# Newton steps of the reciprocal square roots on GpSimd, copies of the value columns on ScalarE

### Which function is being tuned?

```python
xn = _layernorm(x)                       # (x - mean) / sqrt(var + 1e-5)
x = x + _L0_attn_ref(xn, ...) + _L0_ffn_ref(xn, ...)
xn = _layernorm(x)
x = x + _L1_attn_ref(xn, ...) + _L1_ffn_ref(xn, ...)

# in _L0_ffn_ref: product-key choice of 8 of 1024 experts per head, 8 heads
xn = xn * rsqrt(mean(xn * xn) + 1e-6) * norm_w
all_sc = s1[..., :, None] + s2[..., None, :]
fs, pk = top_k(all_sc, 8)

# in _L1_attn_ref: 16 heads of width 8; v = x @ wv are the value columns
o = einsum('hbqk,hbkd->hbqd', attn, v)
```

### What does the change do?

The first guess becomes one operation on VectorE, on half the variance; the twelve operations of the three Newton steps become a GpSimd function, run after the sums of unit 6 and ahead of the addition of unit 3. VectorE works unit 4 before it waits for the roots, instead of after l0_front. The copies of the value columns move to ScalarE, behind l1_out(q) and ahead of l0_simcopy(f), and VectorE waits for the last ones before it writes vnext again.

```diff
+            def inverse_roots(r, f, a_):
+                both = [n for n, b in enumerate((f, a_)) if b is not None]
+                kinds = slice(2 * both[0], 2 + both[-1])
+                c = Marks(pool, s.n_p, r * N_NP)
+                y, w, q = sc[:, kinds, :], sv[:, kinds, :], sq[:, kinds, :]
+                pool.wait_ge(s.n_var, r + 1)
+                for n in range(3):
+                    c.need(c.did(pool.tensor_tensor(q, y, y, ALU.mult)))
+                    c.need(c.did(pool.tensor_tensor(q, q, w, ALU.mult)))
+                    c.need(c.did(pool.tensor_tensor(q, c15[:, kinds, :], q, ALU.subtract)))
+                    ins = pool.tensor_tensor(y, q, y, ALU.mult)
+                    if n < 2:
+                        c.need(c.did(ins))
+                ins.then_inc(s.n_root, 1)
...
                     if u + GRING - 1 in POOL_SUMS:
                         sums(u + GRING - 1)
+                    if u == 3:
+                        inverse_roots(i + 1, f, a)
...
+            def l1_values(j, q):
+                act.wait_ge(s.l1_qkv, j * 2 + 2)
+                if q is not None:
+                    act.wait_ge(s.l1_pv, q * NH + NH)
+                vn = vnext[:].rearrange("p t (c e d) -> p (t c) e d", e=2, d=HD)
+                for e in range(2):
+                    ins = copy(vcols[:, :, e, (HD + 1) * e:(HD + 1) * e + HD], vn[:, :, e, :])
+                ins.then_inc(s.l1_vals, 1)
...
                 if q is not None:
                     l1_out(q)
+                if a is not None:
+                    l1_values(a, q)
                 if f is not None:
                     l0_simcopy(f)
...
-                c.need(c.did(v.tensor_single_scalar(y.bitcast(I32), w.bitcast(I32), 1, ALU.arith_shift_right)))
-                c.need(c.did(ts(y.bitcast(I32), y.bitcast(I32), -1.0, float(0x5F3759DF), ALU.mult, ALU.add)))
-                for _ in range(3):
-                    c.need(c.did(tt(q, y, y, ALU.mult)))
-                    c.need(c.did(stt(q, q, -0.5, w, ALU.mult, ALU.mult)))
-                    c.need(c.did(stt(y, q, 1.5, y, ALU.add, ALU.mult)))
+                ts(sc[:, kinds, :].bitcast(I32), sv[:, kinds, :].bitcast(I32), -0.5, float(0x5F3759DF - (1 << 22)), ALU.mult,
+                   ALU.add).then_inc(s.n_var, 1)
...
+            def roots(r):
+                v.wait_ge(s.n_root, r + 1)
...
                     norm_stats(cn, f, a)
+                units(4, 4)
+                if r is not None:
+                    roots(r)
                 if a is not None:
                     l0_up_2(a)
                 if f is not None:
                     l0_front(f)
-                units(4, 5)
+                units(5, 5)
...
                 if q is not None:
                     l1_norm(q, cq)
-                if a is not None:
-                    l1_values(a)
                 for h in range(NH):
```

More of the change, by code:

```diff
@@ L141, in build @@
         sq = sb("sq", [P, 3, TB])
+        c15 = sb("c15", [P, 3, TB])
         xr = sb("xr", [P, 2, TB, D])
@@ L243, in build @@
             "pe_setup", "act_setup", "dve_setup",
[1 row of a table removed]
+            "v_setup", "l0_tau", "l0_simcopy", "l0_sum", "l0_own", "n_v", "n_var", "n_p", "n_root", "q_v", "rows_back",
             "l0_v", "l0_norm", "l0_xrT_ps", "l0_xrT", "l0_qkv_ps", "l0_sim_ps", "l0_z", "l0_zmax",
@@ L280, in rounds @@
                 at(i)
-        N_L0V, N_NV, N_L1V, N_QV = 11, 14, 22, 1
+        N_L0V, N_NV, N_NP, N_L1V, N_QV = 11, 3, 11, 22, 1
         block = ctx.enter_context(nc.Block())
@@ L348, in _, with masks @@
             pool.dma_start(b2_sb[:], b2.rearrange("(o e) d -> o (e d)", o=1).broadcast_to([P, NE * D])).then_inc(s.loaded_w, 16)
-            def masks(i):
+            def inverse_roots(r, f, a_):
[12 more added lines that the diff above has]
+                ins.then_inc(s.n_root, 1)
+            def masks(i, f, a):
                 def sums(u):
@@ L380, in masks @@
                     pool.tensor_tensor(coef[:, t, :], coef[:, t, :], m[:, u % RING, :], ALU.add).then_inc(s.l0_coef, 1)
-            masks(0)
-            with pool.Fori(1, B) as i:
-                masks(i)
+            inverse_roots(0, 0, None)
+            masks(0, 1, None)
+            with pool.Fori(1, B - 1) as i:
+                masks(i, i + 1, i - 1)
+            masks(B - 1, None, B - 2)
+            inverse_roots(B + 1, None, B - 1)
             pool.wait_ge(s.zeroed, 16 * NZ)
@@ L968, in _ @@
             v.memset(split[:], 0.0)
+            v.memset(c15[:], 1.5)
             v.memset(nmp[:], 0.0).then_inc(s.l1_x2, 1)
@@ L1004, in norm_stats @@
                 c.need(c.did(ins))
-                ins = ts(sv[:, 1 + lo:1 + hi, :], mv[:, lo:hi, :, 1], 1.0, 1e-5, ALU.mult, ALU.add)
+                ins = ts(sv[:, 1 + lo:1 + hi, :], mv[:, lo:hi, :, 1], 0.5, 0.5e-5, ALU.mult, ALU.add)
                 if f is not None:
-                    ins = ts(sv[:, 0, :], mv[:, 0, :, 1], 1.0 + 1e-6, 1e-11, ALU.mult, ALU.add)
+                    ins = ts(sv[:, 0, :], mv[:, 0, :, 1], 0.5 * (1.0 + 1e-6), 0.5e-11, ALU.mult, ALU.add)
                 c.need(c.did(ins))
                 kinds = slice(2 * lo, 1 + hi)
-                y, w = sc[:, kinds, :], sv[:, kinds, :]
-                q = sq[:, kinds, :]
-                c.need(c.did(v.tensor_single_scalar(y.bitcast(I32), w.bitcast(I32), 1, ALU.arith_shift_right)))
-                c.need(c.did(ts(y.bitcast(I32), y.bitcast(I32), -1.0, float(0x5F3759DF), ALU.mult, ALU.add)))
-                for _ in range(3):
-                    c.need(c.did(tt(q, y, y, ALU.mult)))
-                    c.need(c.did(stt(q, q, -0.5, w, ALU.mult, ALU.mult)))
-                    c.need(c.did(stt(y, q, 1.5, y, ALU.add, ALU.mult)))
+                ts(sc[:, kinds, :].bitcast(I32), sv[:, kinds, :].bitcast(I32), -0.5, float(0x5F3759DF - (1 << 22)), ALU.mult,
+                   ALU.add).then_inc(s.n_var, 1)
             def l0_front(i):
@@ L1134, in l1_front @@
                     a = c.did(tt(rb[:].rearrange("p (c e) -> p c e", e=2), src, bc(sinv[:, t], 2, 2), ALU.mult))
+                    if t == 0:
+                        since(v, s.l1_vals, j, 1, 1)
                     c.did(cp(vnext[:, t, :], bank[1 + t][:, 256:384]))
@@ L1196, in l1_norm @@
                    bc(r, 3, HD), ALU.mult).then_inc(s.l1_o, 1)
[L1198 to L1203, removed]
             def l1_out(j):
```

### Where does the old version spend its time?

One profiled execution on the slowest core, in us unless ns is written; L12 is line 12 of the kernel. 1 busy time (PEld: TensorE's weight loads), 2 busy tenths in 40 slices (PEclk: granted clock), 3 DMA queues, 4 the chain that ended last, 5 costly groups with the idle time before them and its releaser, 6 DMA issues. The chain is left out here.

```text
span 1730.0 us, 23056 instructions
## 1 busy us (share of the span) xinstructions
PE 1198.8 (69%) x6472; PEld 733.3 (42%) x6473; DVE 1483.1 (86%) x3296; ACT 492.9 (28%) x1205; POOL 1087.9 (63%) x540
## 2 busy tenths in 40 slices
PE   2425367686887776776667686767676767788897
PEld 2214243444453343534344443444343434353686
DVE  2889999999999999999999999999999999843254
ACT  1202214151324232232314151414232232322343
POOL 1588666667576666666656657576666666707276
PEclk9656568686767686777868686868686777776898
DMA  9000000000000000000000000000000000011232
GB/s 327 1 0 3 1 4 1 7 1 3 3 3 3 3 3 3 3 3 3 0 6 0 3 3 3 3 3 3 3 3 3 3 3 4 4 52 52 33 48 33
DMA packets 33632, 27.65 MB, mean 16 GB/s; under 512 B 3968, under 2 KB 30112, under 8 KB 33472
## 3 DMA queue, kind: packets, MB, share of 16 engines
q0 software_dynamic: 8464, 12.08, 2.9%
q1 hardware_dynamic: 22848, 13.33, 2.8%
q10 hardware_dynamic: 2288, 1.85, 0.4%
HBM read 16.22 MB, written 11.48 MB: 16 GB/s over the span
## 5 line engine op out<-in xcount | busy, mean ns | idle before, releaser
L380 POOL TENSOR_TENSOR coef<-coef,m 128x1024 f32<-128x1024 f32 x208 | 556.2, 2674 | 367.0 <-DVE m L1107 364.2
L362 POOL TENSOR_TENSOR g<-sims 128x1024 f32<-128x1024 f32 x208 | 429.8, 2073 | 146.4 <-ACT sims L780 99.1
L1107 DVE SCALAR_TENSOR_TENSOR m<-g,tau 128x1024 f32<-128x1024 f32 x224 | 425.1, 1921 | 7.5 <-POOL coef L380 6.9
L479 PE MATMUL bank<-mask_q,ident_b 128*128 128x256 bf16 x256 | 96.6, 377 | 163.0 <-DVE smax L1178 130.6
L519 PE MATMUL bank<-pT,vaug 128*32 128x256 f32 x512 | 173.8, 424 | 35.4 <-ACT pT L892 35.4
L892 ACT ACTIVATE pT<-bank 128x384 f32<-128x384 f32 x256 | 123.2, 487 | 200.2 <-PE bank L507 200.0
L479 PEld LDWEIGHTS bank<-mask_q,ident_b 128*128 128x128 bf16 x256 | 27.3, 107 | 231.2 <-DVE smax L1178 170.5
L547 PE MATMUL bank<-cst,xr 128*128 128x128 f32 x64 | 17.9, 435 | 141.7 <-DVE xr L1023 140.9
L1177 DVE TENSOR_REDUCE smax<-bank 128x1 f32<-128x256 f32 x256 | 105.9, 414 | 10.4 <-PE bank L481 3.6
L520 PE MATMUL bank<-pT,vaug 128*32 128x128 f32 x512 | 105.8, 291 | 0.0
L480 PE MATMUL bank<-KT,QT 48*128 48x256 bf16 x256 | 95.4, 373 | 0.0
(11 more groups left out here) (202 smaller groups left out, 2793.7 us busy)
## 6 DMA issues: line engine op xcount, KB each, us to landing
w_sb<-in_L_ffn_w POOLq DMA_DIRECT2D x2, 2048.0 KB, 18.9
xs<-xsorted SPq DMA_DIRECT2D x39, 65.0 KB
xsorted<-hid POOLq DMA_DIRECT2D x5, 455.0 KB, 8.9
xn1rows<-xn SPq DMA_DIRECT2D x16, 128.0 KB, 1.8
out_dram<-xall SPq DMA_DIRECT2D x16, 128.0 KB, 1.8
xall<-in_L_attn_hidden_states SPq DMA_DIRECT2D x3, 640.0 KB, 28.9
coef<-in_shape_constants SPq DMA_DIRECT2D x1, 1024.0 KB, 8.5
coef<-xn1rows SPq DMA_DIRECT2D x1, 960.0 KB, 7.1
```

The source lines that it names most:

```text
L362: pool.tensor_tensor(g[:, u % GRING, :].rearrange("p (a b) -> p a b", a=NKEYS), bc(sm[:, hu, 0, :], 2, NKEYS), bc(sm[:, hu, 1, :], 1, NKEY ...
L380: pool.tensor_tensor(coef[:, t, :], coef[:, t, :], m[:, u % RING, :], ALU.add).then_inc(s.l0_coef, 1)
L479: mm(b[:, 128:384], ident_b[:], mask_q[:], start=True, stop=False, skip_group_check=True)
L1107: stt(dst, gu, tau[:, u:u + 1], gu, ALU.is_ge, ALU.mult).then_inc(s.l0_mask, 1)
```

### How fast was the old version?

| what | value |
|---|---|
| timed runs | 1725.12, 1729.86, 1730.68 us (median 1729.86) |
| span of the profiled execution (no other time is listed for it) | 1730.0 us |
| VectorE (DVE) busy | 1483.1 us, 86% |
| GpSimd (POOL) busy | 1087.9 us, 63% |
| TensorE (PE) busy | 1198.8 us, 69% |
| ScalarE (ACT) busy | 492.9 us, 28% |

### What was predicted before the run?

It counted time in which VectorE or GpSimd works, since they shut each other out. Copies gain 3 us, Newton loses 2 us, net 1 us a round: 1729.9 - 16 = 1714 us, range 1675 to 1752.

### Faster or slower?

The kernel after took 1719.82 us (median of five runs, 1718.04 to 1722.93), the kernel before 1730.39 us beside it: 10.6 us less by these medians. The profiled execution took 1718.04 us, its span is 1716.2 us.

What follows compares the result with a forecast made beforehand.

Steps and rivals of the forecast that it cites:

- The basis: VectorE and GpSimd operations exclude each other, so time in which either works was counted, not VectorE's busy time.
- The value copies: Value-column copies moved to ScalarE, so reductions from PSUM need not wait and unit 15 comes earlier: 3 us a round gained.
- the copies' 3.6 us: VectorE's time in the value copies each round, 2 x 1793 ns, most of which the prediction thought could be had.
- The Newton steps: Newton steps moved from VectorE to GpSimd, with unit 4 ahead of the scalings: 2 us a round lost.
- The waits: Newton part: waits between GpSimd's small operations, scalings of xr and xn meeting 2.34 us additions, later projection less covered.
- 3.2 us and more: Twelve Newton operations added on GpSimd at 270 ns each, plus waits between them; unit 4 covers 2.5 us.
- The sum: Whole kernel: 3 us gained less 2 us lost, net 1 us a round, 16 us in all, giving 1714 us.
- The other side: Rival: each scaling waits for a further GpSimd operation, 32 us lost, 1762 us; slower by over 0.3% given 0.32.
- this rival's 5 us: Newton part's loss a round if each scaling waits for a further GpSimd operation, against 3 us gained.

### Why was the prediction right?

The main cause of the measured outcome is that the change holds two effects that nearly cancel. Moved alone, the value columns' copies made the kernel 38.3 us faster (1693.05 against 1731.36 us); moved alone, the Newton steps, with the new place of unit 4, made it 34.6 us slower (1765.98 us). Together they measured 10.6 us faster, 1719.82 against 1730.39 us.

**The basis: VectorE and GpSimd shut each other out, so busy time is not the cost.** Right. The change took 127.5 us of busy time off VectorE, and the kernel gained 10.6 us. Most of the time taken off was waiting for GpSimd's operations, which remain, and the 127.5 us are what is left after other instructions grew: the two scalings of xn1 went from 344 to 2100 ns each, the four of xr from 340 to 844 ns. The reductions of the score maxima out of PSUM are not touched by it: they took 414 ns before and 416 ns after, with GpSimd's additions running beside them. The Trainium skill, "SBUF — State Buffer", section "Who interferes with whom", states this as a lock on a port pair that GpSimd shares with VectorE's operations in a two-port mode or with two SBUF inputs, held for a whole instruction, with tensor_reduce exempt on this chip; the trace of after agrees, in that the first guess, on six elements, lasted 1.77 us while GpSimd's sums ran and ended 0.04 us after them.

**The value copies: 3 us a round of gain.** The mechanism was right, the size too large. The copies stood on VectorE ahead of sixteen pairs of reductions and two units, and each waited for a GpSimd operation (in one round of before the first took 1.64 us, until an addition had ended, and the second 1.95 us, until the sums of unit 15 had). Without them VectorE begins the reductions 3.4 us earlier, while GpSimd adds, and the last unit comes sooner. GpSimd's wait for the next scores fell from 4.58 to 2.34 us with the copies moved alone, which is 2.24 us a round. The other 1.3 us of the copies' 3.6 us were not to be had: with the gap closed, GpSimd's last three additions run back to back and the last unit waits for the third of them (it takes 2.30 us in the kernel after, where a unit alone takes 1.28 us), and then the unit's own time and ScalarE's copy of the scores (1.06 us) remain as the wait.

**The Newton steps: 2 us a round of loss.** The net size was right: the stretch with the norm and the projection grew by 1.8 us a round in the trace of after, and this half moved alone cost 34.6 us, 2.2 us in each of 16 rounds. The waits were named rightly too. The twelve operations on GpSimd, forecast as 3.2 us and more, took 5.2 us from 703.67 to 708.87: ten of 0.20 us with gaps, and two that waited for unit 4. VectorE, after unit 4, waited 2.96 us for them. Then the scalings fell on GpSimd's operations and took 7.2 us, and TensorE's projection, now covered by one unit instead of two, left VectorE idle for 2.98 us.

But the 2 us were taken and not added up, and that they came out is in part luck. Counted from the addition of unit 1, VectorE read the projection's result (z) 27.4 us later in after and 22.3 us later in before, 5.1 us of loss. Over 3 us of it came back ahead of the sums of unit 10, because what follows z no longer met GpSimd's operations: VectorE's masking of unit 6 took 1.28 us where it took 3.01 us in a round of before, and a tensor_scalar on zmax, four elements a partition, became short (groups by line, VectorE, 700 to 1100 us; before, then after):

```profile
L1038 DVE TENSOR_SCALAR zmax<-zmax 128x4 f32<-128x4 f32 x5 | 8.2, 1639 | 0.2
L1067 DVE TENSOR_SCALAR zmax<-zmax 128x4 f32<-128x4 f32 x5 | 0.8, 170 | 0.2
```

The prediction has no term for this gain.

Two runs weigh the parts. With unit 4 alone put ahead of the scalings and the Newton steps left on VectorE the kernel lost 20.7 us. With the whole change, but GpSimd's additions held until xr was scaled, it took 1691.27 us, some 29 us less than the change as it stands, though VectorE's 2.98 us of idling remained. So the loss came mainly from the scalings falling on GpSimd's operations; no run times the twelve small operations by themselves. Even so held, the Newton steps on GpSimd gained nothing that these runs can tell: with the value copies moved alone the kernel took 1693.05 us (1689.47 to 1697.52, against 1686.19 to 1695.92).

**The sum: 1714 us.** The round was forecast 1 us shorter and is 0.55 us shorter; 16 us were forecast, 10.6 us measured, within the range. The step that was mis-sized is the 3 us of the value copies, which measured 2.2 to 2.4 us.

**The other side: 1762 us, if each scaling waits for a further GpSimd operation.** The wait happened, but three GpSimd operations passed, not six: after the addition of unit 4 GpSimd had to wait for unit 5, and the last three scalings ran free. The scalings lengthened by 5.6 us a round, close to this rival's 5 us, but the round lost only some 2 us by the whole Newton part, since over 3 us came back behind z. With the value copies left on VectorE the same wait makes a kernel of 1765.98 us, so the sign of the change hung on the copies.

**What stays open.** By the medians the halves apart make 38.3 - 34.6 = 3.7 us of gain, and together 10.6 us. The timed runs leave room for that: the ratios apart multiply to 0.9769 x 1.0196 = 0.9960, against 0.9946 together, and each of the three is uncertain by 0.0016 to 0.0032. The traces hint at a small difference in TensorE's clock. From the addition of unit 5 to the sums of unit 10 the granted clock averaged 0.83 with both halves and 0.77 in one round with the Newton half alone, between its two levels of 1.2 and 2.4 GHz (0.50 and 1), behind a wait of 14.2 and 13.6 us for xr; the four matmuls of the projection of xr took 2.45 and 2.93 us. But over nine rounds the two kernels differ less than in that one: from the addition of unit 1 to the sums of unit 10 the Newton half alone took 33.8 to 34.0 us in seven of them and 32.9 to 33.0 us in two, both halves 33.5 us in each. On average that is 0.2 us a round, some 3 us in 16. Why the clock differs no run shows, nor what it costs by itself.

### What carries over to other kernels?

Where two engines shut each other out, moving small operations from one to the other frees little: count the time in which either of them must work and look for stretches in which one idles for the other. Take an operation that waits off the place ahead of work that need not wait (here 38 us from two small copies in each of 16 rounds), and keep small operations that feed a long chain clear of the other engine's long ones, even if that engine has to stand still for 2 us (here some 29 us). A change of two parts that act on different stretches is best timed in two parts.

### What did the runs show of the hardware?

When VectorE had a run of six scalings and GpSimd a run of long operations, neither kept the other out for its whole run: they took turns, so that an addition, sums and an addition of 2.34, 1.91 and 2.34 us spread 1.6 us of scalings over 7.2 us. The first three scalings took 2.25, 1.95 and 2.38 us and each ended less than 0.1 us after one of these operations; the other three, with GpSimd idle, took 0.8 us together.

A GpSimd tensor_tensor on 128x6 elements takes 0.20 us when undisturbed, close to the 0.17 us of the same size on VectorE; in a chain of dependent ones they start 0.28 us apart on GpSimd and 0.20 us apart on VectorE.
